# Cross attention of a Perceiver block: plain scores for the maxima, turned scores for the exponentials

### What is the reference?

```python
def _L0_xattn_ref(q, k, v, Wq, bq, Wk, bk, Wv, bv, Wo, bo):
    HEADS = 16
    D_MODEL = 512
    IMG_MODEL = 256
    D_K = D_MODEL // HEADS
    qh = (q @ Wq + bq).reshape(B, LQ, HEADS, D_K).transpose(0, 2, 1, 3)
    kh = (k @ Wk + bk).reshape(B, LKV, HEADS, D_K).transpose(0, 2, 1, 3)
    vh = (v @ Wv + bv).reshape(B, LKV, HEADS, D_K).transpose(0, 2, 1, 3)
    scores = jnp.einsum('bhqd,bhkd->bhqk', qh, kh) * scale
    attn = jax.nn.softmax(scores, axis=-1)
    out = jnp.einsum('bhqk,bhkd->bhqd', attn, vh)
    return out.transpose(0, 2, 1, 3).reshape(B, LQ, D_MODEL) @ Wo + bo

x = x + _L0_xattn_ref(_layernorm(x, axis=-1), ctx_512, ctx_512, ...)
x = x + _L0_attn_ref(_layernorm(x, axis=-1), ...)
x = x + _L0_ffn_ref(_layernorm(x, axis=-1), ...)
```

### Which lines change?

Scores are formed twice. During the projection, as soon as a chunk of a group of four heads' keys is there, 12 matmuls with 32 rows each give the plain scores (queries on partitions) of four heads into four banks, and one reduction takes their maxima. After the last chunk the negated maxima are turned into rows. In the loop, each of 32 steps takes four heads and two tiles of 128 keys: scores are formed with the keys on partitions, from 64 rows that hold two heads, against queries of which one head's rows are zero; a matmul with ones adds the negated maxima first. One exponential goes over two banks and writes the probabilities in the form in which the values' matmul takes them. Sums are no longer accumulated by ScalarE: VectorE adds up the probabilities tile by tile, and a matmul with a row of ones sums them over the keys. The stacks of keys and queries, their DMAs, the turned probabilities and their copies are gone; the bias of the values is added in the end. Projection products take banks in turn from a pool of four. The weights read ahead for the next stages are loaded at other points.

```diff
-PE_STEPS = (("weigh", 2, 3), ("turn", 1, 1), ("scores", 0, 3), ("turn", 1, 2), ("scores", -1, 0), ("weigh", 1, 0),
-    ("weigh", 1, 1), ("turn", 1, 3), ("scores", -1, 1), ("turn", 0, 0), ("scores", -1, 2), ("weigh", 1, 2))
-ACT_STEPS = (("exp", 1, 3), ("parts", 2, 0), ("keep", 1, 1), ("exp", 0, 0), ("exp", 0, 1), ("keep", 1, 3), ("exp",
-    0, 2))
-DVE_STEPS = (("keep", 1, 0), ("max", 0, 2), ("max", 0, 3), ("negate", 0, 0), ("keep", 1, 2), ("max", -1, 0), ("max",
-    -1, 1))
-KEPT_BY_ACT = (1, 3)
+PROJECTION = (("k", 0, 0), ("k", 0, 1), ("low", 0, 0), ("k", 0, 2), ("low", 0, 1), ("k", 0, 3), ("low", 0, 2),
+    ("low", 0, 3), ("turn", 1), ("xq",), ("v", 0, 0), ("v", 0, 1), ("q",), ("v", 0, 2), ("v", 0, 3), ("max", 0, 0),
+    ("k", 1, 0), ("low", 1, 0), ("max", 0, 1), ("k", 1, 1), ("k", 1, 2), ("low", 1, 1), ("low", 1, 2), ("max", 0,
+    2), ("k", 1, 3), ("low", 1, 3), ("turn", 2), ("max", 0, 3), ("v", 1, 0), ("v", 1, 1), ("max", 1, 0), ("v", 1,
+    2), ("max", 1, 1), ("v", 1, 3), ("turn", 3), ("max", 1, 2), ("k", 2, 0), ("low", 2, 0), ("max", 1, 3), ("k", 2,
+    1), ("k", 2, 2), ("low", 2, 1), ("low", 2, 2), ("max", 2, 0), ("k", 2, 3), ("low", 2, 3), ("max", 2, 1), ("k",
+    3, 0), ("k", 3, 1), ("low", 3, 0), ("low", 3, 1), ("max", 2, 2), ("k", 3, 2), ("low", 3, 2), ("max", 2, 3),
+    ("k", 3, 3), ("v", 2, 0), ("low", 3, 3), ("max", 3, 0), ("v", 2, 1), ("v", 2, 2), ("max", 3, 1), ("v", 2, 3),
+    ("max", 3, 2), ("v", 3, 0), ("v", 3, 1), ("max", 3, 3), ("v", 3, 2), ("shift", 0), ("v", 3, 3))
+PAIRS = 8
...
-    qstack = sb("qstack", [P, H, P], F32R)
...
+    qpair_hi, qpair_lo = sb("qpair_hi", [P, NG, 2, P], F32R), sb("qpair_lo", [P, NG, 2, P], F32R)
+    ones = sb("ones_a", [P, P], F32R)
+    one_row = sb("one_row", [P, DK])
+    shift_cols = sb("shift_cols", [P, NG, 2, P])
+    shift_rows = sb("shift_rows", [P, NG, 2 * P], F32R)
...
-    probT = sb("probT_a", [P, NC, 512])
-    parts_sb = sb("parts_sb", [P, H, P])
+    added = slot_hi_words[0].rearrange("p (s i n) -> p s i n", s=2, i=2)
...
-    score = ps("score_a", [P, 5, 512])
-    turnb = ps("turn_a", [P, 2, 512])
-    outb = score[:, 4]
-    miscb = ps("misc_a", [P, 512])
-    parts = miscb[:, 0:P]
+    score = ps("score_a", [P, 4, 512])
+    unit = ps("unit_a", [P, 4, 512])
+    shift_bank, y_bank = unit[:, 2], unit[:, 3]
+    mix_bank, total_bank = ([unit[:, i, P * n:P * n + P] for i in range(2)] for n in range(2))
...
-        for at, (part, ready) in enumerate(((q_hi, qhi_ready), (q_hi, qhi_ready), (q_lo, qlo_ready))):
-            sp.wait_ge(ready, 1)
-            for j in range(4):
-                dst = qstack[DK * at:DK * at + DK].rearrange("p (g j) t -> p j g t", j=4)[:, j]
-                sp.dma_start(dst.bitcast(F32), part[DK * j:DK * j + DK].bitcast(F32)).then_inc(qstack_loaded, 16)
...
-        def stack_keys(h, cols=slice(0, S)):
-            g, r = h // 4, DK * (h % 4)
-            for at, part in enumerate((kT_hi, kT_lo, kT_hi)):
-                sp.dma_start(kstack[h % NST][DK * at:DK * at + DK, cols].bitcast(F32), part[g][r:r + DK, cols].bitcast(F32)
-                             ).then_inc(stack_loaded[h % NST], 16)
...
+        load_ahead(2)
+        sp.wait_ge(v_done, 4 * NC)
         load_ahead(1)
...
+        load_ahead(0)
+        sp.wait_ge(s_done, PAIRS)
...
+        def keep_values(c, t):
+            act.wait_ge(v_done, 4 * c + t + 1)
+            nc.scalar.copy(vrow[:, 4 * c + t], unit_bank("v", c, t)).then_inc(v_ready, 1)
...
-        def exponentials(h, c):
-            act.wait_ge(nmax_ready, h + 1)
-            nc.scalar.activation(prob[:, h % 2, 512 * c:512 * c + 512], score_bank(h, c), ACT.Exp, bias=rowmax[:, h % 2:h % 2 + 1],
-                                 accum_out=sums[:, c, h:h + 1]).then_inc(p_ready, 1)
-        def keep_turned(h, c):
-            wait_turned(act, h, c)
-            nc.scalar.copy(probT[:, c], turnb[:, c % 2]).then_inc(pT_act, 1)
-        def keep_parts(h, _):
-            act.wait_ge(pv_done, h + 1)
-            nc.scalar.copy(parts_sb[:, h], parts).then_inc(parts_ready, 1)
...
+        def exponentials(n):
+            act.wait_ge(s_done, n + 1)
+            if n >= 4:
+                act.wait_ge(pv_done, n - 3)
+                act.wait_ge(added_ready, added_by(n - 4))
+            at = 2 * (n % 2)
+            nc.scalar.activation(probT[:, n % 4], score[:, at:at + 2], ACT.Exp).then_inc(p_ready, 1)
...
-        def keep_values(c, ts=range(4)):
-            for t in ts:
-                dve.wait_ge(kv_done, 8 * c + 4 + t + 1)
-                nc.vector.tensor_tensor(vrow[:, 4 * c + t], unit_bank(c, 4 + t), bvB[:], ALU.add).then_inc(v_ready, 1)
...
+        def largest(c, g):
+            n = part_no[(c, g)]
+            dve.wait_ge(part_done, n + 1)
+            nc.vector.tensor_reduce(partmax[:, g, :, c], score[:], AX.X, ALU.max).then_inc(partmax_ready, 1)
+            if c == NC - 1:
+                minus_largest(g, n)
+        def minus_largest(g, n):
+            cols = shift_cols[:, g].rearrange("p b (i r) -> p i b r", i=2)
+            heads = minus_max[:, g].rearrange("p (i b) -> p i b", i=2)
+            dve.wait_ge(partmax_ready, n + 1)
+            nc.vector.tensor_reduce(minus_max[:, g], partmax[:, g], AX.X, ALU.max, negate=True).then_inc(shift_step, 1)
+            dve.wait_ge(shift_step, 3 * g + 1)
+            dve.wait_ge(zeros_made, 3)
+            nc.vector.tensor_copy(cols[:, :, :, 0].bitcast(F32R), heads).then_inc(shift_step, 1)
+            dve.wait_ge(shift_step, 3 * g + 2)
+            nc.vector.tensor_tensor(cols[:, :, :, 1], heads, cols[:, :, :, 0], ALU.subtract).then_inc(shift_step, 1)
...
+        def add_pair(n):
+            g, p = divmod(n, PAIRS)
+            out = added[:, g % 2]
+            dve.wait_ge(p_ready, n + 1)
+            if p == 1 and g >= 2:
+                dve.wait_ge(totals_done, g - 1)
+            elif p > 1:
+                dve.wait_ge(added_ready, added_by(n - 1))
+            before = probT[:, (n - 1) % 4] if p == 1 else out
+            nc.vector.tensor_tensor(out, before, probT[:, n % 4], ALU.add).then_inc(added_ready, 1)
+        def weighted(g):
+            dve.wait_ge(totals_done, g + 1)
+            nc.vector.reciprocal(inverse[:, g], total_bank[g % 2]).then_inc(inverse_ready, 1)
+            dve.wait_ge(inverse_ready, g + 1)
+            nc.vector.tensor_tensor(mixT[:, g], mix_bank[g % 2], inverse[:, g], ALU.mult).then_inc(mixT_ready, 1)
...
-            nc.tensor.matmul(score_bank(h, c), qstack[0:3 * DK, h], kstack[h % NST][0:3 * DK, 512 * c:512 * c + 512], start=True,
-                             stop=True).then_inc(s_done, 1)
...
+        def part_scores(c, g):
+            n = part_no[(c, g)]
+            if n == 0:
+                pe.wait_ge(qhi_ready, 1)
+                pe.wait_ge(qlo_ready, 1)
+            else:
+                pe.wait_ge(partmax_ready, n)
+            pe.wait_ge(k_ready, 4 * c + g + 1)
+            cols = slice(512 * c, 512 * c + 512)
+            for at, (q, k) in enumerate(((q_hi, kT_hi), (q_hi, kT_lo), (q_lo, kT_hi))):
+                for j in range(4):
+                    r = slice(DK * j, DK * j + DK)
+                    ins = nc.tensor.matmul(score[:, j], q[r, g], k[g][r, cols], start=at == 0, stop=at == 2)
+            ins.then_inc(part_done, 1)
...
-                ins = nc.tensor.transpose(turnb[:, c % 2, t * P:(t + 1) * P], prob[:, h % 2, at:at + P], ident[:])
-            ins.then_inc(pT_done, 1)
...
+        def turned_scores(n):
+            g, p = divmod(n, PAIRS)
+            if n == 0:
+                pe.wait_ge(partmax_ready, len(part_no))
+                pe.wait_ge(qpairs_ready, 8)
+                pe.wait_ge(zeros_made, 5)
+            if n >= 2:
+                pe.wait_ge(p_ready, n - 1)
+            if p == 0:
+                pe.wait_ge(shift_ready, g + 1)
+            rows = [slice(64 * i, 64 * i + 64) for i in range(2)]
+            banks = [score[:, 2 * (n % 2) + i] for i in range(2)]
+            for i in range(2):
+                nc.tensor.matmul(banks[i], ones[rows[i]], shift_rows[rows[i], g].unsqueeze(1).to_broadcast([64, 2, 2 * P]),
+                                 start=True, stop=False)
+            for t in range(2):
+                at = (2 * p + t) * P
+                for k, q in ((kT_hi, qpair_hi), (kT_lo, qpair_hi), (kT_hi, qpair_lo)):
+                    for i in range(2):
+                        ins = nc.tensor.matmul(banks[i][:, 256 * t:256 * t + 256], k[g][rows[i], at:at + P],
+                                               q[rows[i], g].rearrange("p b t -> p (b t)"), start=False,
+                                               stop=t == 1 and q is qpair_lo)
+            ins.then_inc(s_done, 1)
...
+        def weigh(n):
+            g, p = divmod(n, PAIRS)
+            if n == 0:
                 pe.wait_ge(v_ready, 4 * NC)
+            if p == 0 and g >= 2:
+                pe.wait_ge(mixT_ready, g - 1)
+            pe.wait_ge(p_ready, n + 1)
```

(244 more changed lines are left out.)

234 lines of the change are left out of this document (71 added, 163 removed).

### What did one profiled run look like?

The page is one execution under the profiler, slowest core; times in us unless marked ns, Lnnn a source line. Parts: engine busy times, 40 slices in busy tenths (PEclk is TensorE's granted clock), DMA queues, the critical chain, the costliest instruction groups (busy, mean ns, idle before and its releaser), DMA issues.

```text
span 713.4 us, 10246 instructions; the slowest of 8 cores (705.2 to 713.4 us)
## 1 busy us (share of the span) xinstructions
PE 589.6 (83%) x3606; PEld 467.7 (66%) x3606; DVE 528.1 (74%) x833; ACT 423.3 (59%) x884; POOL 432.5 (61%) x330
## 2 busy tenths in 40 slices
PE   8998958997978797777976789786898688977778
PEld 4885736756666586656865568665686566865657
DVE  3657846956558678976899867897689968779683
ACT  3323856855437664566954668467684576735852
POOL 0100000016554897777997689777898778967785
PEclk9999988999899989889998999898999889989999
DMA  7336999854159668943798328881399813997110
GB/s 212 99 68 140 203 225 222 259 150 161 39 85 279 222 200 189 352 138 100 237 246 297 98 100 267 268 284 60 107 300 255 257 59 124 309 236 247 43 37 8
DMA packets 71839, 128.06 MB, mean 179 GB/s; under 512 B 7527, under 2 KB 20905, under 8 KB 70350
## 3 DMA queue, kind: packets, MB, share of 16 engines
q1 hardware_dynamic: 71790, 127.41, 62.8%
HBM read 113.89 MB, written 0.13 MB: 160 GB/s over the span
## 4 chain that ended last, share of the span: by engine, by line
PE 33%; DVE 29%; ACT 5%; issue 4%; DVEq 0%; ACTq 0%
DVE ring_raw_as L1186 12%; PE proj L1723 7%; PE proj L1724 7%; PE proj L1731 6%; PE score L1818 3%; ACT prob L1348 2%; DVE qkv_rows L1519 2%; DVE prob L1553 2%; DVE qkv_rows L1203 1%; PE turnb L1803 1%; DVE negmax L1543 1%; DVE rnorm L1532 1%; DVE ss L1503 1%; PE score L1731 1%; PE proj L1739 1%
## 5 line engine op out<-in xcount | busy, mean ns | idle before, releaser
L1186 POOL TENSOR_TENSOR ring_raw_as<-ring_raw,ring_hi 128x512 fp32r<-128x512 f32 (+2 forms) x249 | 346.4, 1426 | 56.7 <-ACT ring_hi L1180 56.7
L1180 ACT CAST ring_hi<-ring_raw 128x1024 fp32r<-128x1024 f32 (+2 forms) x184 | 174.1, 1000 | 0.3
L1186 DVE TENSOR_TENSOR ring_raw_as<-ring_raw,ring_hi 128x512 fp32r<-128x512 f32 (+3 forms) x125 | 154.7, 1289 | 0.8 <-ACT ring_hi L1180 0.8
L1723 PE MATMUL proj<-ring_hi,xt 128*128 128x512 f32 (+1 forms) x288 | 121.3, 422 | 0.9 <-ACT xt L1300 0.9
L1724 PE MATMUL proj<-ring_raw_as,xt 128*128 128x512 f32 (+1 forms) x288 | 118.0, 410 | 0.0
L295 POOL TENSOR_TENSOR ring_raw_as<-ring_raw,ring_hi 128x1024 fp32r<-128x1024 f32 x9 | 23.9, 2686 | 143.0 <-ACT ring_hi L461 143.0
L1731 PE MATMUL proj<-ring_hi,xt 128*128 128x512 f32 (+1 forms) x288 | 78.9, 394 | 0.5 <-DVE xt L1473 0.5
L1723 PEld LDWEIGHTS proj<-ring_hi,xt 128*128 128x128 f32 x288 | 59.6, 207 | 14.6 <-ACT xt L1300 2.2
L1724 PEld LDWEIGHTS proj<-ring_raw_as,xt 128*128 128x128 f32 x288 | 59.8, 208 | 10.7
L1731 PEld LDWEIGHTS proj<-ring_hi,xt 128*128 128x128 f32 x288 | 55.6, 199 | 11.1 <-DVE xt L1473 0.9
L604 DVE TENSOR_REDUCE chunkmax<-score_a 128x1 f32<-128x512 f32 x64 | 43.4, 686 | 22.8 <-PE score_a L778 22.8
(11 more groups left out here) (246 smaller groups left out, 1310.7 us busy)
## 6 DMA issues: line engine op xcount, KB each, us to landing
ring_raw<-in_L_ffn_Wqkv_dram SPq DMA_DIRECT2D x36, 1024.0 KB, 7.5
ring_raw<-in_L_ffn_W_dram SPq DMA_DIRECT2D x34, 1024.0 KB, 12.2
ring_raw<-in_L_ffn_Wo_dram SPq DMA_DIRECT2D x12, 1024.0 KB, 17.2
ring_raw<-in_L_ffn_W_dram SPq DMA_DIRECT2D x12, 684.0 KB, 5.9
ring_raw_as<-ring_hi SPq DMA_DIRECT2D x16, 256.0 KB, 9.2
ring_hi<-ring_hi SPq DMA_DIRECT2D x14, 256.0 KB, 13.3
ring_raw<-in_L_ffn_W_dram SPq DMA_DIRECT2D x5, 512.0 KB
ring_raw_as<-ring_raw_as SPq DMA_DIRECT2D x8, 256.0 KB, 9.7
```

The lines of the kernel that those rows point to most:

```text
L1180: ins = nc.scalar.copy(hi[g % RING][:, ts, 0:n], raw[g % RING][:, ts, 0:n])
L1186: ops.tensor_tensor(piece(lo, g, t), piece(raw, g, t), piece(hi, g, t).bitcast(F32), ALU.subtract).then_inc(done.sem, 1)
L1723: nc.tensor.matmul(dst, high(t)[r], hi[g % RING][r, t, cols], start=first and t == 0, stop=False)
```

### What were the times without the change?

| | us |
|---|---|
| median of 3 runs | 713.28 |
| lowest, highest | 712.3, 714.04 |
| profiled execution, span of its slowest core (core 6) | 713.4 |
| spans of the other cores in it | 705.2 to 709.0 |
| TensorE busy over the span | 589.6 (83%) |
| VectorE busy | 528.1 (74%) |
| ScalarE busy | 423.3 (59%) |
| GpSimd busy | 432.5 (61%) |

### What was expected?

The prediction took TensorE to bound the cross attention's head loop, and alternating maxima and matmuls to delay its start: 713.3 - 35 + 21 = 699 us, plus 2 us for imperfect overlap, gives 701 us, range 688 to 718 us.

### Faster or slower?

The kernel now needs 0.85% more time.

The changed kernel took 720.05 us (median of 9 runs, 718.15 to 721.71) against 714.04 us for the kernel before (median of 9, 712.3 to 719.59). The ratio is 1.0085, 95% interval 1.0058 to 1.0112: slower by 0.85%, or 6.0 us, which is clear of the noise though under 2%.

| | before | changed |
|---|---|---|
| first scores of the head loop on TensorE | 58.1 | 89.2 |
| residual added behind the cross attention | 152.2 | 158.2 |
| end of the causal attention | 187.5 | 193.3 |
| whole kernel, median of the runs | 714.0 | 720.1 |

What follows compares the result with a forecast made beforehand.

Steps and rivals of the forecast that it cites:

- 12 us of gain: Whole kernel: predicted to go from 713.3 us to 701 us, by a faster head loop less a later start.
- The kernel before loses 83 us in its loop: Cross attention, old head loop: TensorE takes 70 us for 16 heads, plus 12.8 us waiting for stacked keys.
- A matmul of 512 columns costs 10/48 = 0.208 us: Projection matmul rate on TensorE, used to price the turned scores in the new loop.
- Row groups of the array work side by side: Score matmuls overlap on TensorE: 0.83 us a pair in the loop, 0.65 us for three rounds before each maximum.
- The strongest rival: Row groups do not overlap: loop costs 27 us, maxima nearly 30 us more, about 750 us; chance of slower 0.15.
- The loop takes 48 us: New head loop: 19 us weighing, 27 us turned scores, plus totals and output products; 35 us less than before.
- 2 for an imperfect overlap: Allowance for row groups of TensorE overlapping imperfectly: 2 us taken back from the gain.
- ScalarE and VectorE fit beneath: New head loop: 32 ScalarE blocks over 1.0 us each and 28 VectorE additions of about 1.22 us hide under TensorE.
- The loop starts at 86 to 88 us: Projection ahead of the loop: maxima and matmuls alternate, about 3.2 us a step, delaying the start from 66 us; loss 21 us.
- The layers behind are unchanged: Layers after the cross attention start earlier and are otherwise unchanged.

### Why was the prediction wrong?

**The main cause.** The changed kernel is 6 us slower than the one before because its head loop waits for the output weight. That weight is loaded into the slot that held the second head group's keys, so SyncE starts the load only when the last scores of that group are done, at 117.15 us on core 3. The next thing that TensorE has in its order is the output product of the first group, which needs it. TensorE waited until 122.75 us, came back at half clock (granted 0.50 against 1.00), and the double step of the loop took 11.55 us (10.6 to 12.4 over the cores) where one with an output product takes 4.1. With the weight loaded before the loop into a slot that is free by then, the cross attention ended at 150.1 in place of 158.2 us, ahead of the 152.2 us of the kernel before, and the whole kernel took 1.0016 times (0.9959 to 1.0073) and, on another chip, 0.9969 times (0.9916 to 1.0021) the time before, where the change as it is took 1.0085 times (1.0058 to 1.0112). The removal of the wait alone thus takes the slowdown away. It brings the kernel level with the one before and not to the 12 us of gain that were forecast: that part is missing because TensorE's own work in the loop was put too low.

Point by point:

- *The kernel before loses 83 us in its loop from 66 us on, 12.8 of them waiting for stacked keys.* The size was about right: 86 us lie between 66 us and the residual. The wait is too large as a typical value: it is 12.8 us on the core that was read, the slowest, and 6.7 to 10.9 us on the other seven.
- *A matmul of 512 columns costs 10/48 = 0.208 us.* Too low: the 48 matmuls in that stretch include short turns of 128 columns. The long ones follow one another at 0.227 us.
- *Row groups of the array work side by side.* Right. In steady rows four matmuls of 32 rows and 512 columns leave TensorE after 0.23 us, as one projection matmul does, and two of 64 rows and 256 columns after 0.12 us. The whole group of twelve, with its ends, took 0.90 us where 0.65 was counted, three times quicker than twelve one behind the other. The Trainium skill, "TensorE: Matmul & The Clock Gate", Part 3, has 3.07 times the speed for four such row tiles; here it was nearly four times in steady rows and about three over the group. The strongest rival, about 750 us if they did not overlap (its terms add up to some 756), fell.
- *The loop takes 48 us.* This is the step that failed. From its first scores to the residual it took 69 us, where the forecast comes to 53: 48, 2 for an imperfect overlap, and some 3 that lie behind the loop in the kernel before too. 9 of the 16 us are the wait for the output weight, the half clock behind it and, for less than one, the small stops without a known cause: the sum had no term for the wait, though in the changed kernel the load stands behind the sixteenth step of the loop and the product behind the same scores. The other 7 us are TensorE's own work: without the wait it takes 60 us. The double step takes 3.08 us where the forecast came to 2.82, which is 16 x 0.26 = 4 us: its scores take 2.07 us where 1.66 were counted (0.208 us for 512 columns was too low, and the pair of ones matmuls behind a weighing takes 0.34), its weighing 1.01 where 1.16 were. Four totals of 0.90 us, four output products of 1.06 and three turns of 0.36 make 8.9 us where 2 were counted, and 1.4 us is a wait for VectorE ahead of the last output product.
- *ScalarE and VectorE fit beneath.* Right: without the ones matmuls the double step fell to 2.63 us, so TensorE sets it.
- *The loop starts at 86 to 88 us, since reductions and their matmuls alternate on one set of banks, 3.2 us a step from 33 us on.* It started at 89.2 us, but that this is near was in part luck, for two errors cancelled. The first reduction began at 27.7 us on core 3 (27.5 to 29.1 over the cores), and the steps were 3.9 us apart. The reason was only half right too. With reductions of about 0.7 in place of 2.29 us the loop started 9.3 us sooner, not 25, for TensorE was then 99% busy. Projection products and plain scores fill TensorE nearly as far as the reductions fill VectorE; with one pass in place of three the start moved by 4.1 us.
- *The layers behind are unchanged.* Right: the cross attention, the causal attention and the kernel end 6.0, 5.8 and 6.0 us later.

So the forecast of 701 us missed 720 by 19: 9 us of the wait and what goes with it, 7 us of TensorE's own work in the loop, 2 us of a later start, and 1 us because the kernel before took 714.0 us beside the changed one where the forecast started from 713.3. Forming the scores twice cost about what it was said to cost (the loop began 23 us behind the 66 us of the kernel before, where 21 were forecast). What was wrong was what the loop would give back.

### What carries over to other kernels?

When a change alters which buffers are alive, write down for each load the event that frees its buffer and the first instruction that needs it, in the consuming engine's order; if the two are neighbours, the whole transfer is exposed, and TensorE pays again at half clock behind it (here 5.6 us of wait and some 8.4 us in all). In a loop that TensorE bounds, price also what is done once a group (sums by matmul, an fp32 output product, turns): here they were 9 us of 60. Take the rate of a matmul from the distance of its own starts, not from a count in a stretch that mixes shapes. Before calling a chain of reductions the bound, compare TensorE's busy share in the same stretch: with 87% busy, removing 25 us from VectorE gave 9.

### What was not expected of the hardware?

Pairs of matmuls on the two halves of the array kept their overlap through the whole loop: 0.12 us a pair of 256 columns, 0.34 us for a pair of 512 behind a weighing and 0.22 us behind other scores (99.19 to 99.41 on core 3 of the changed kernel). After the wait for the output weight the clock was granted at 0.50 until 128 us, at 0.88 from 128 to 130 and in full only from there on, although TensorE had resumed at 122.75; the slow stretch adds to the 5.6 us of the wait itself. Four cores of the changed kernel, and two of the one with the early weight, show a stop of 0.8 to 1.4 us at one place in the middle of the second group's scores, for which the trace names no wait; it is left open.
